# The second layer's v laid out by TensorE, the zero rows and turned bias behind the first projections, and a pass's rows stored by SP's queue

### Which function is being tuned?

```python
x = x + attn_a(layernorm(x))   # 16 heads of 8, along the 256 positions, with relative bias
x = x + ffn(layernorm(x))
x = x + attn_b(layernorm(x))   # 16 heads of 8, ACROSS the 32 sequences, position by position
x = x + ffn(layernorm(x))

# attn_b: query (L=32 sequences, N=256 positions, 128)
qkv = einsum('lne,fe->lnf', query, qkv_proj) + qkv_bias
q, k, v = heads(qkv)                         # (N*16, L, 8)
out = softmax(SCALE * q @ k.T) @ v
out = out @ out_proj.T + out_bias

# ffn
out = expert(x, sg, su, sd)                  # the shared expert
for e in range(7):
    out = out + w[..., e:e+1] * expert(x, rg[e], ru[e], rd[e])
```

### What was edited?

1. In layer B, TensorE computes v straight in the order that the mix wants, by 64 small matmuls into column groups of bank E1 (before: 4 matmuls). ScalarE copies from there into one of two buffers, `vw2`. The trip through DRAM and VectorE's copy are gone. The bias of v is added behind the mix, in ScalarE's copy of the context. Layer B's lists of steps are written anew for this.
2. GpSimd issues the zero rows' scatters and cuts the shared weights after it has kept the rows of the first pass. TensorE turns the bias after the first projections, its load is cut in four, and ScalarE and VectorE share its copies.
3. The store of a pass's rows is issued by SP in place of ScalarE, in both layers.

```diff
     "B": {
         "pe": """
-            h2.qk.1 e0.down.0 h2.v.0 e0.end.0 u2.bscores.0 u2.bscores.1 e1.turn2.0 u2.bscores.2 e1.logits.0
-            e1.gate.0 e1.up.0 u2.bscores.3 e1.gate.1 e1.up.1 u2.bmix.0 e1.gate.2 u2.bmix.1 u2.bmix.2 h3.turn1.0
-            e1.up.2 u2.bmix.3 e1.rank.0 h3.qk.0 u2.bout.0""",
+            e0.up.1 e0.gate.2 u1.bmix.2 e0.up.2 h2.turn1.0 u1.bmix.3 h2.qk.0 e0.rank.0 u1.bout.0 h2.qk.1 e0.down.0
+            u2.bscores.0 e0.end.0 u2.bscores.1 u2.bscores.2 e1.turn2.0 h2.v.0 e1.logits.0 e1.gate.0 u2.bscores.3
+            e1.up.0 u2.bmix.0 e1.gate.1 u2.bmix.1""",
         "act": """
-            e0.gate.0 u1.bscores.2 h1.vcopy.0 e0.gate.1 u1.bscores.3 e0.gate.2 u1.bmix.0 u1.bmix.1 h2.turn1.0
-            u1.bmix.2 u1.bmix.3 h2.qk.0 e0.share.0 h2.qk.1 e0.sum.0 e0.end.0 e1.turn2.0 u2.bscores.0 u2.bscores.1""",
+            h2.qk.0 h2.qk.1 e0.sum.0 e1.turn2.0 u2.bscores.0 u2.bscores.1 u2.bscores.2 h2.vcopy.0 e1.gate.0
+            e1.gate.1 u2.bscores.3 u2.bmix.0 e1.gate.2 u2.bmix.1 u2.bmix.2 h3.turn1.0 e1.share.0 u2.bmix.3""",
         "dve": """
-            h3.stats1.0 e0.rank.0 e0.rank.1 e0.rank.2 e0.rank.3 u1.bout.0 e0.rank.4 e1.stats2.0 e0.share.0
-            e0.share.1 e0.share.2 e0.share.3 h2.v.0 e0.end.0 e1.xn2.0 h3.xn1.0 u2.bscores.0 u2.bscores.1 u2.bsum.0
-            u2.bscores.2 u2.bsum.1 e1.gate.0 u2.bprobs.0 e1.up.0 u2.bsum.2 u2.bscores.3 e1.gate.1 u2.bprobs.1
-            u2.bsum.3 u2.bprobs.2 e1.logits.0 e1.route.0 e1.gate.2 e1.up.1 u2.bprobs.3 e1.route.1 e1.route.2
-            e1.route.3 e1.route.4 e1.up.2""",
+            h3.stats1.0 e0.rank.0 e0.share.0 e0.rank.1 e0.rank.2 e0.rank.3 e0.rank.4 u1.bout.0 e1.stats2.0
+            e0.share.1 e0.share.2 e0.share.3 u2.bscores.0 e0.end.0 e1.xn2.0 u2.bscores.1 u2.bscores.2 u2.bsum.0
+            u2.bsum.1 h3.xn1.0 u2.bsum.2 u2.bprobs.0 e1.gate.0 u2.bprobs.1 e1.up.0 u2.bscores.3 u2.bprobs.2
+            e1.gate.1 u2.bsum.3 e1.logits.0 e1.up.1 e1.route.0 e1.gate.2 u2.bprobs.3 e1.up.2 e1.route.1 e1.route.2
+            e1.route.3 e1.route.4""",
         "pool": """
-            e0.rows.0 e1.newton.0 e0.scatter.0 e0.scatter.1 e1.cut2.0 e1.cut2.1 e0.scatter.2 u2.bsum.0 u3.keep.0
-            u2.bsum.1 u2.bsum.2 e0.scatter.3 u2.bsum.3 e0.scatter.4 e0.scatter.5 e0.scatter.6 e0.scatter.7""",
+            e1.newton.0 e0.scatter.0 e0.scatter.1 e1.cut2.0 e1.cut2.1 u2.bsum.0 u2.bsum.1 e0.scatter.2 u2.bsum.2
+            u3.keep.0 e0.scatter.3 u2.bsum.3 e0.scatter.4 e0.scatter.5 e0.scatter.6 e1.rows.0 e0.scatter.7""",
         "sync": """
-            h3.load.0 h2.vstore.0 h2.vload.0""",
+            h3.load.0 e0.end.0""",
...
-    vr = big[:, 2 * SPOTS * D:3 * SPOTS * D]
-    vw = sb("vw", [P, SPOTS, GROUPS, 4, DH])
+    vw2 = [v.rearrange("p (s g h d) -> p s g h d", s=SPOTS, g=GROUPS, h=4)
+           for v in (sb("vw", [P, SPOTS * D])[:, :], big[:, 2 * SPOTS * D:3 * SPOTS * D])]
...
+    FLIP_BANKS = ("T0", "T1", "O", "Y")
+    def copy_bias(eng, copy, k):
+        for h in range(k, HEADS, 2):
+            eng.wait_ge(flipped, h + 1)
+            copy(bias_a[:, h, :], bank[FLIP_BANKS[h % 4]][:, 0:3 * P]).then_inc(bias_ready[k], 1)
     def copy_probs(eng, copy, done, p, n):
         eng.wait_ge(transposed, p.count(A_ONLY(UNITS), n + 1))
         eng.wait_ge(mixed, p.count(CONTEXTS, (n - PT_RING) // 4 + 1))
+        if p.first and n < PT_RING:
+            eng.wait_ge(ws_cut, 2)
...
-                elif step == "vstore":
-                    sp.wait_ge(v_out, p.count(1, 1))
-                    if not p.first:
-                        sp.wait_ge(vr_landed, p.i * 16)
-                    for j in range(4):
-                        sp.dma_start(v_dram.rearrange("m (t j d) -> j m t d", t=TOK, j=4)[j], vnew[32 * j:32 * j + 32, :, :]
-                                     ).then_inc(v_stored, 16)
-                elif step == "vload":
-                    sp.wait_ge(v_stored, (p.i + 1) * 64)
-                    sp.wait_ge(v_laid, p.before(B_ONLY(1)))
-                    four = bass.AP(v_dram.tensor, v_dram.offset, [[0, 4], [SPOTS * D, 32], [1, SPOTS * D]])
-                    sp.dma_start(vr, four).then_inc(vr_landed, 16)
...
+                elif step == "end":
+                    sp.wait_ge(xo_ready, p.count(1, 1))
+                    if p.kind == "A":
+                        dst = x2[bass.ds(p.i * CHUNK, CHUNK), :].rearrange("(t p) d -> p t d", p=P)
+                        sp.dma_start(dst, xo[:, :, :]).then_inc(stored, 16)
+                    else:
+                        for j in range(4):
+                            sp.dma_start(positions(out, p.i, j), xo[32 * j:32 * j + 32, :, :]).then_inc(stored, 16)
...
-            sp.dma_start(bias_a, skewed).then_inc(bias_landed, 16)
+            for k in range(4):
+                sp.dma_start(bias_a[:, 4 * k:4 * k + 4, :], skewed[:, 4 * k:4 * k + 4, :]).then_inc(bias_landed[k], 16)
...
+            def cut_shared():
+                pool.wait_ge(ws_landed, 16)
+                pool.tensor_copy(ws[:, :, 0, :], ws_raw).then_inc(ws_cut, 1)
+                pool.wait_ge(ws_cut, 1)
+                pool.tensor_tensor(ws[:, :, 1, :], ws_raw, ws[:, :, 0, :].bitcast(F32), ALU.subtract).then_inc(ws_cut, 1)
+            def clear_rows():
+                for t in range(TOK):
+                    pool.indirect_dma_start(
+                        out=regions[:, :], out_offset=bass.IndirectOffsetOnAxis(ap=index2[0][:, 0, t:t + 1], axis=0),
+                        in_=tail[:, t, :], in_offset=None).then_inc(cleared, 16)
+                for n, done in enumerate(added + added + [spare_rows, spare_rows]):
+                    t = n % TOK
+                    pool.indirect_dma_start(
+                        out=(x2, out)[n // TOK], out_offset=bass.IndirectOffsetOnAxis(ap=tail[:, t, D + 1:D + 2].bitcast(I32), axis=0),
+                        in_=tail[:, t, 0:D], in_offset=None).then_inc(done, 16)
...
+                        if p.first:
+                            cut_shared()
+                            clear_rows()
...
+                    if p.first and n == 1:
+                        copy_bias(act, act.copy, 0)
...
-                    act.wait_ge(vr_landed, (p.i + 1) * 16)
-                    act.wait_ge(b_mixed, p.before(B_ONLY(TOK)))
+                    act.wait_ge(v_done, p.count(1, 1))
+                    act.wait_ge(b_mixed, p.count(B_ONLY(TOK), -TOK))
                     for k in range(4):
                         r = slice(32 * k, 32 * k + 32)
-                        last = act.activation(vw[r, :, :, k, :], vr[r].rearrange("p (s g h d) -> p s g h d", s=SPOTS, g=GROUPS, d=DH)[:, :, :, k, :],
-                                              ACT.Copy)
+                        src = bank["E1"][r, :].rearrange("p (s g d) -> p s g d", s=SPOTS, g=GROUPS)
+                        last = act.activation(vw2[p.i % 2][r, :, :, k, :], src, ACT.Copy)
...
-                        last = act.activation(ctxT[r, n * P:(n + 1) * P].rearrange("p (j l) -> p j l", j=4), src, ACT.Copy)
+                        last = act.activation(ctxT[r, n * P:(n + 1) * P].rearrange("p (j l) -> p j l", j=4), src, ACT.Identity,
+                                              bias=bcol[r, 2, 0:1])
...
+                    if p.first and n == 1:
+                        copy_bias(dve, dve.tensor_copy, 1)
...
+                    if p.kind == "A" and p.first and n == 1:
+                        for h in range(HEADS):
+                            pe.wait_ge(bias_landed[h // 4], 16)
+                            if h >= 4:
+                                pe.wait_ge(bias_ready[h % 2], h // 2 - 1)
+                            pe.matmul(bank[FLIP_BANKS[h % 4]][:, 0:3 * P], flip, bias_a[:, h, :], start=True, stop=True
+                                      ).then_inc(flipped, 1)
+                elif step == "v" and p.kind == "A":
                     pe.wait_ge(qk_out, p.count(2, 1))
                     for t in range(TOK):
-                        last = pe.matmul(bank["E1"][:, t * P:(t + 1) * P], xnT[:, t * P:(t + 1) * P], proj_vo[:, half, :],
+                        last = pe.matmul(bank["E1"][:, t * P:(t + 1) * P], xnT[:, t * P:(t + 1) * P], proj_vo[:, 0, :],
                                          start=True, stop=True)
+                    last.then_inc(v_done, 1)
+                elif step == "v":
+                    pe.wait_ge(qk_out, p.count(2, 1))
+                    w = proj_vo[:, 1, :].rearrange("p (g h d) -> p g h d", g=GROUPS, h=4)
+                    for spot in range(SPOTS):
+                        for k in range(4):
+                            last = pe.matmul(bank["E1"][32 * k:32 * k + 32, 32 * spot:32 * spot + 32],
+                                             xnT[:, 32 * spot:32 * spot + 32], w[:, :, k, :], start=True, stop=True,
+                                             tile_position=(0, 32 * k))
                     last.then_inc(v_done, 1)
```

(60 more changed lines are left out.)

25 lines of the change are left out of this document (12 added, 13 removed).

### What does the profiler show before the change?

How to read it: one execution, slowest core, us unless ns; L and a number is a source line. 1 busy time by engine, 2 the same in 40 slices (tenths; PEclk the granted TensorE clock), 3 DMA queues, 4 the chain that set the end, 5 groups by cost and what they waited for, 6 DMA issues and landing times. The chain is left out here.

```text
span 2333.9 us, 39713 instructions
## 1 busy us (share of the span) xinstructions
PE 1794.3 (77%) x10948; PEld 1229.9 (53%) x10948; DVE 1559.8 (67%) x5490; ACT 1238.9 (53%) x2637; POOL 1111.1 (48%) x1591
## 2 busy tenths in 40 slices
PE   4899999999999975999882465664664655899984
PEld 2666666666666653666551343543443543666653
DVE  2899999999999964666562365564564654566653
ACT  2888888889888851333331343443543532333331
POOL 3134333444333343777764244443453444477776
PEclk9999999999999987999995687787787886999997
DMA  4222222222222104877762112122122122678774
GB/s 132 62 74 69 77 75 80 66 85 71 73 78 75 54 25 160 174 176 174 163 138 37 38 53 65 47 56 62 46 58 61 46 63 70 182 170 184 174 164 74
DMA packets 176172, 217.64 MB, mean 93 GB/s; under 512 B 25825, under 2 KB 120290, under 8 KB 173906
## 3 DMA queue, kind: packets, MB, share of 16 engines
q1 hardware_dynamic: 105938, 168.92, 25.1%
q0 software_dynamic: 52352, 37.79, 10.7%
q10 hardware_dynamic: 17664, 8.39, 1.3%
HBM read 122.31 MB, written 59.14 MB: 78 GB/s over the span
## 5 line engine op out<-in xcount | busy, mean ns | idle before, releaser
L834 ACT ACTIVATE z<-z,nm 128x256 f32<-128x256 f32 x1024 | 450.0, 505 | 24.3 <-DVE nm L1003 21.2
L1003 DVE CUSTOM_DVE_ANT_0 z<-bank_S,big 128x256 f32<-128x256 f32 x1024 | 377.5, 419 | 53.1 <-PE bank_S L1292 50.5
L1302 PE MATMUL bank_T<-cst,z 128*128 128x128 f32 x2048 | 308.3, 283 | 9.9 <-ACT z L834 5.0
L722 POOL DMA_INDIRECT regions<-xs,index x256 | 254.6, 995 | 112.8 <-issue 100.4
L748 POOL DMA_INDIRECT x<-yrows,rows x152 | 236.4, 1555 | 115.5 <-issue 110.8
L748 POOL DMA_INDIRECT out_x<-yrows,rows x152 | 235.9, 1552 | 114.2 <-issue 92.7
L1302 PEld LDWEIGHTS bank_T<-cst,z 128*128 128x128 f32 x2048 | 227.3, 142 | 83.5 <-issue 38.1
L469 ACT COPY probT<-bank_T 128x512 f32<-128x512 f32 x448 | 249.2, 578 | 25.8 <-PE bank_T L1302 23.0
L1340 PE MATMUL bank_S<-probT,vw 128*128 128x128 f32 x256 | 55.5, 389 | 246.6 <-ACT vw L825 246.6
L1432 PE MATMUL bank_Y<-hid,wdb 128*128 128x512 f32 (+1 forms) x456 | 235.0, 597 | 1.1 <-DVE hid L1203 1.1
L674 POOL TENSOR_TENSOR h<-h,ctxt 128x64 f32<-128x64 f32 x128 | 41.0, 321 | 398.2 <-DVE ctxt L1018 398.2
(11 more groups left out here) (190 smaller groups left out, 4248.4 us busy)
## 6 DMA issues: line engine op xcount, KB each, us to landing
wb<-w_parts SPq DMA_DIRECT2D x76, 704.0 KB, 4.9
rows<-regions SPq DMA_DIRECT2D x76, 260.0 KB, 2.8
big<-v_dram SPq DMA_DIRECT2D x16, 1024.0 KB
wdb<-in_wd SPq DMA_DIRECT2D x76, 192.0 KB, 5.5
qx<-qk_hi SPq DMA_DIRECT2D x128, 64.0 KB, 2.1
kx<-qk_hi SPq DMA_DIRECT2D x128, 64.0 KB, 2.1
kx<-qk_lo SPq DMA_DIRECT2D x128, 64.0 KB, 2.1
qx<-qk_lo SPq DMA_DIRECT2D x128, 64.0 KB, 2.1
```

What stands on the lines that cost most here:

```text
L722: pool.indirect_dma_start(out=regions[:, :], out_offset=bass.IndirectOffsetOnAxis(ap=index[:, k, t:t + 1], axis=0), in_=xs[:, k, t, :], in ...
L834: last = act.activation(zt, zt, ACT.Exp, bias=nm[:, n % NM_RING, t:t + 1], scale=-1.0)
L1003: last = dve.tensor_tensor_reduce(z[:, n % Z_RING, t * SEQ:(t + 1) * SEQ], bank[s][:, t * SEQ:(t + 1) * SEQ], bias_a[:, h, P - P * t:P - P ...
L1302: last = pe.transpose(bank[f"T{n % 2}"][:, c:c + P], z[:, n % Z_RING, t * SEQ + k * P:t * SEQ + (k + 1) * P], ident)
```

### How long did it take before?

| what | value |
|---|---|
| time, median of 3 | 2331.38 us (2323.47 to 2338.67) |
| time of the profiled execution | 2336.02 us |
| its span | 2333.9 us |
| PE, DVE, ACT, POOL busy | 1794.3, 1559.8, 1238.9, 1111.1 us |
| mean granted TensorE clock | 0.899 |
| first and last layout copy of v (L825) | 1294.0 and 1932.6 us |

### What did the forecast say?

The prediction took ScalarE's wait for the load of v to bound layer B's passes, and TensorE to bound them afterwards. Its sum was 2331 - 198 (layer B) - 12 (start) - 3 (layer A) = 2118 us, predicted as 2120, range 2060 to 2190 us.

### Did it help?

Faster: a run takes 10.0% less time than it did.

The kernel after took 2097.6 us (median of 3, 2095.96 to 2101.17) against 2331.38 us. The ratio is 0.9004, with a 95% interval of 0.8964 to 0.9044. That is 234 us less, and the predicted time was 2120 us.

What follows compares the result with a forecast made beforehand.

Steps and rivals of the forecast that it cites:

- The main cause: Layer B: ScalarE's wait for the load of v, 15.4 us a pass, bounds the passes; removing it gives 198 us.
- TensorE's new work: Layer B: 64 small float32 matmuls, about 128 instructions, add 5 to 10 us a pass, less 1.1 us of old v.
- TensorE at 28 to 30 us as the new bound: Layer B: TensorE, from 24.8 us a pass to some 28 to 30 us, becomes the bound, so not all 15.4 us return.
- the period of 30 us: Layer B: each pass takes 30 us in place of 42.4 us, 12.4 us less, times 16 is 198 us.
- The 24.8 us of TensorE: Layer B: TensorE's work a pass before the change, said to be read from the second window.
- About 12 us less at the start and 3 us in layer A: Start: projections and spreads overlap zero rows and turned bias, about 12 us; layer A: one ScalarE DMA issue fewer, 0 to 5 us.
- The way to the other side: Layer B: small matmuls cost 0.26 us each, 33 us on TensorE, pass 55 us, kernel about 2520 us; slower by over 1%: 0.02.

### Why was the prediction right, and where its terms were off?

**The main cause.** A pass of layer B took 42.4 us because ScalarE stood 15.4 us in each for the load of v, with TensorE and VectorE behind it. The change takes the load away. The stage of layer B, from the last add of the first layer's blocks to the first add of the second's, fell from 762.0 to 542.0 us, and the period of its passes from 42.4 to 28.4 us. That is 220 of the 239 us by which the two profiled spans differ (2333.9 and 2094.5 us). The prediction read this from the chain of waits and named 198 us for it. The mechanism was right.

**Why the wait was so long, which the prediction did not ask.** The load was one DMA whose outermost dimension was its 4 copies, and it kept 3.8 of 16 DMA engines busy; its megabyte took 19.5 us from issue to use. With nothing changed in the kernel before but this load issued as four, it took 7.7 us, ScalarE's wait fell from 246.3 to 49.2 us over the 16 passes, and the kernel took 2132.98 us (ratio 0.9135). So 196 of the 220 us come from mending that load alone. Computing v in place by TensorE gives 14 us beyond a well issued load, and the new lists of steps 10 us.

**TensorE's new work, put at 5 to 10 us a pass: it was 1.30 us.** The prediction priced 128 instructions at 37 ns (weight loads of 32 columns) to 0.13 us (matmuls with full weights). By these prices they would be 4.7 to 16.6 us, so the upper end of its estimate was also too low for its own rows. They took 10 ns each. With the same matmuls ordered so that one column group of the array is used 16 times in a row, they took 3.94 us, 31 ns each: what makes them cheap is the rotation through four column groups. In the kernel's time the two orders hardly differ: the stage was 4.7 us longer.

**TensorE at 28 to 30 us as the new bound: wrong.** TensorE was busy 22.4 us of the 28.4 us. Its new work was small, and its granted clock was 1.00, where it had been 0.80 while TensorE stood waiting in each pass. What sets the period now is a chain through VectorE (busy 24.1 us a pass), ScalarE and TensorE. With 2.65 us of VectorE's row sums added a pass, the pass grew by 2.75 us; but when the norm, moved to another place, took 11.6 us less of VectorE's time in all, only 4.8 us came back. With 2.4 us of ScalarE work added it grew by 1.8 us, with 5.3 us of TensorE work by 2.8 us, and with 2.64 us of it by 0.3 us: TensorE has some 2.4 us of slack. That the period of 30 us came near the 28.4 us measured is luck in part, since it was worked out from TensorE's load. It was 1.6 us too long. The stage of layer B fell by 220 us in place of 198, and this 22 us is about what lies between 2120 us and the measured 2097.6 us. (The 24.8 us of TensorE that the prediction starts from are of the first of its two windows, 1340 to 1880 us, and not of the second.)

**About 12 us less at the start and 3 us in layer A: about right.** The first softmax operation came at 40.5 us in place of 50.1 us. With the old start put back into the new kernel it took 2108.27 us against 2098.19 us, so the start is worth 10 us. The span of layer A's softmax operations fell from 798.9 to 794.4 us. With the stores issued by ScalarE again the kernel took 2094.2 us, so the stores gave nothing that can be measured, and the cause of those 4.5 us was not looked for.

**The way to the other side.** The prediction feared 0.26 us for each small matmul, 33 us a pass. None of v's small matmuls was that slow. But the fear of many small instructions was sound in kind: with each small matmul done five times, the kernel took 2336.18 us, all of the gain gone. TensorE stood 1.5 to 2.4 us between bursts of 256 instructions, and its granted clock fell to 0.79. One set, 128 matmul instructions and 128 weight loads, is just 256 instructions, and ran at full pace.

**What the new lists were worth.** With layer B's old order kept, the new kernel took 2108.76 us: the stage is 9.9 us longer. The order was a detail beside the load.

**What the change cost, which the prediction left out.** The bias of v went into ScalarE's context copies, which took 0.36 us in place of 0.27 us, and the new order put the next pass's norm beside GpSimd's multiplications, 0.55 us an operation in place of 0.38 us. With both put right and a shorter start the kernel took 2069.15 us.

### What carries over to other kernels?

Where a chain of waits ends in a DMA, look at the DMA share of that stretch before designing the transfer away. Here 24% of 16 engines under one megabyte pointed to a badly shaped transfer, and an edit of a few lines gave 196 of 220 us.

To know what bounds a pass, add a known piece of work to one engine at a time. VectorE's added row sums came back whole and ScalarE's copies by three quarters, though it was only 68% busy. Such an answer holds for the place where the work was added: of the time saved on VectorE's norm less than half came back. Add two sizes where you can: TensorE gave back half of 5.3 us but a tenth of 2.64 us, which is a fixed slack of some 2.4 us and not a rate. Look at the granted clock of each such run too, since it was 0.94 to 0.95 in two of them.

Then take work from where the pass answered: shorter copies on ScalarE, a norm moved away from GpSimd's work and a shorter start brought 2069.15 us, 29 us below the kernel after. The first two only took back what the change itself had added.

### What did the runs show of the hardware that was not expected?

- Small float32 matmuls (128 rows, 32 x 32 out) took 10 ns an instruction when four column groups took turns, and 31 ns with one group at a time.
- With v's small matmuls done five times, TensorE worked off 256 instructions in 1.6 to 1.9 us (in the pass shown) and then stood for 1.5 to 2.4 us, with one more 16.4 KB packet on the instruction queue for each 256. A single burst of 256, as in the kernel after, showed no such pause.
- One DMA of 1 MB with 4 as its outermost dimension kept 3.8 of 16 engines busy; four DMAs with 32, in its place, kept 14 busy.
- VectorE's norm (128x128, tensor_scalar) took 0.55 us an operation beside GpSimd's multiplications and 0.37 us where GpSimd issues DMA. At the start four took 3.32 us beside GpSimd's casts and 1.36 us without them.
- ScalarE's context copy of 32x128 took 0.36 us as Identity with a bias per partition, and 0.26 us as Copy.
